# Window attention with a depthwise convolution: P split into halves in its own layout and transposed by DMA in place of TensorE

## What was changed

ScalarE and VectorE now split the normalised P into its float16 halves as it lies (tile ph, in SBUF), and two DMA transposes per row turn these halves into the tile pt that attention reads; TensorE's transposes of P, and the copies out of PSUM, are gone. The attention of row r - 2 moves between the two halves of the Q/K projection of row r; that of an image's last row stays ahead of the rest of the convolution. The loads and stores of images are cut and placed otherwise in the queue, the tile kd has its head halves outermost, so that the spread of K writes whole runs, and the taps are built from row 1 on in place of row 2. The small weights of the taps come in one transfer.

```diff
-        Pn = sb("Pn", [P, PAIRS, KC, 2, DH])
-        pt = sb("pt", [P, 2, 2, ROW], F16)
+        Pn = sb("Pn", [P, PAIRS, KC, 2, T])
+        ph = sb("ph", [P, 2, 2, PAIRS // 2, KC, 2, DH], F16)
+        pt = sb("pt", [P, 2, 2 * PAIRS * KC // 2, P], F16)
...
-        kd = kd_flat[:].rearrange("p (u o e w t) -> p u o e w t", u=2, o=KC, e=2, t=T)
-        kd_rows = kd_flat[:].rearrange("p (u o e t) -> p u o e t", u=2, o=KC, e=2)
+
+        kd = kd_flat[:].rearrange("p (e u o w t) -> p u o e w t", u=2, o=KC, e=2, t=T)
+        kd_rows = kd_flat[:].rearrange("p (e u o t) -> p e u o t", u=2, o=KC, e=2)
...
+        EARLY, LATE = 2 * KC, KC
...
+        def p_split(u, b):
+
+            return ph[:, b, u, :, :, :, 0:T].rearrange("p r o e k -> p (r o e) k")
...
-        TAPS_BY_ROW = (0, 0, 0, 3, 5, 7, 9, 11, TAP_GROUPS)
+        TAPS_BY_ROW = (0, 0, 2, 4, 6, 8, 10, 12, TAP_GROUPS)
...
-        CONV_BEFORE, CONV_BEFORE_LAST = 2, 3
-        LOAD_ROWS = range(3, 7)
+        CONV_BEFORE, CONV_BEFORE_LAST = 3, 3
+        LOAD_ROWS, STORE_ROWS = range(2, 2 + EARLY), range(2 + EARLY, 2 + EARLY + KC)
...
-                    sp.dma_start(kd_rows[p, :, :, e], k[p]).then_inc(k_spread, 16)
+                    sp.dma_start(kd_rows[p, e], k[p]).then_inc(k_spread, 16)
+
+            def turn_p(i, r):
+
+                for b in range(2):
+                    sp.wait_ge(p_lo, i * R2 + 2 * r + b + 1)
+                    if r:
+                        sp.wait_ge(pv_done, i * R1 + r)
+                    sp.dma_start_transpose(pt[:, b], ph[:, b].rearrange("p u r o e k -> p (u r o e k)")).then_inc(
+                        p_turned, 16)
...
-                    if r <= 2:
-                        if i:
-
-                            sp.wait_ge(res_done, (i + 1) * R2)
-                            store(i - 1, r - 1, HALF, N1)
-                    elif i + 1 < B and r in LOAD_ROWS:
-
-                        sp.wait_ge(pv_done, i * R1 + r - 1)
-                        if r == LOAD_ROWS[0]:
-                            sp.wait_ge(stored, i * STORES * 16)
-                        n = PIECES // len(LOAD_ROWS)
-                        load(i + 1, range(n * (r - LOAD_ROWS[0]), n * (r - LOAD_ROWS[0] + 1)))
+                    if i + 1 < B and r in LOAD_ROWS:
+
+                        sp.wait_ge(s_done, i * R2 + 2 * r)
+                        if i and r == LOAD_ROWS[0]:
+
+                            sp.wait_ge(stored, (i * STORES - KC) * 16)
+                        kc, part = divmod(r - LOAD_ROWS[0], 2)
+                        load(i + 1, kc, 0, HALF, (slice(0, WS // 2), slice(WS // 2, WS))[part])
+                    elif i and r in STORE_ROWS:
+
+                        sp.wait_ge(s_done, i * R2 + 2 * r)
+                        store(i - 1, r - STORE_ROWS[0], HALF, N1)
                     if r < N1 or i + 1 < B:
                         spread_k(i, r)
+                    turn_p(i, r - 1)
                 if i + 1 < B:
+                    if i:
+
+                        sp.wait_ge(stored, i * STORES * 16)
+                    for kc in range(KC):
+                        load(i + 1, kc, HALF, N1)
...
+            def attend(i, r):
+
+                pe.wait_ge(p_turned, (i * R1 + r + 1) * 2 * 16)
+                pe.wait_ge(v_lo, i * R2 + 2 * (r + 1))
                 if r:
 
                     pe.wait_ge(o_read, i * R2 + 2 * r)
-                for b in range(2):
-                    pe.wait_ge(p_ready, i * R2 + 2 * r + b + 1)
-                    for p in range(2 * b, 2 * b + 2):
-                        for ob in range(KC):
-                            s = ((p % 2) * KC + ob) * P
-                            m = nc.tensor.transpose(ps[:, OB + b, s:s + P],
-                                                    Pn[:, p, ob].rearrange("p e k -> p (e k)"), ident[:])
-                    m.then_inc(pt_done, 1)
-
-            def attend(i, r):
-
-                pe.wait_ge(pt_lo, i * R2 + 2 * (r + 1))
-                pe.wait_ge(v_lo, i * R2 + 2 * (r + 1))
                 for j in range(N2):
                     for n, (u, v) in enumerate(PASSES):
                         for e, ob in QUARTERS:
                             rows = slice(DH * e, DH * (e + 1))
-                            at = (j // 2 % 2 * KC + ob) * T2 + j % 2 * T
+                            g, at = j // 2 % 2 * KC + ob, j % 2 * DH
                             m = nc.tensor.matmul(ps[DH * ob:DH * (ob + 1), OB + e, j * T:(j + 1) * T],
                                                  v_head(u, r * N2 + j, ob)[rows],
-                                                 pt[rows, v, j // WB, at:at + T],
+                                                 pt[rows, j // WB, v * PAIRS * KC // 2 + g, at:at + T],
                                                  start=(n == 0), stop=(n == NP - 1))
                 m.then_inc(pv_done, 1)
...
+                    if r >= 2:
+                        attend(i, r - 2)
                     if r < N1 or ahead:
                         project_qk(i, r, (2, 3))
                     else:
                         convolve(i, range(before))
-                    transpose_p(i, r - 1)
-                    if i == 0 and r == 1:
-                        transpose_weff()
                     for g in taps_here[1:]:
                         build_taps(r, g)
                     if r < N1:
@@ -692,7 +695,7 @@
                         all_scores(i, r)
                     elif ahead:
                         convolve(i, range(before))
-                    attend(i, r - 1)
+                attend(i, N1 - 1)
...
-            def pt_high(i, r, banks):
-                for b in banks:
-                    act.wait_ge(pt_done, i * R2 + 2 * r + b + 1)
-                    nc.scalar.copy(tokens(pt[:, 0, b]), pt_source(b)).then_inc(pt_hi, 1)
+            def p_high(i, r):
+                for b in range(2):
+                    act.wait_ge(p_ready, i * R2 + 2 * r + b + 1)
+                    if r or i:
+
+                        act.wait_ge(p_turned, (i * R1 + r) * 2 * 16)
+                    nc.scalar.copy(p_split(0, b), Pw[:, b]).then_inc(p_hi, 1)
...
-            def pt_low(i, r, banks):
-                for b in banks:
-                    dve.wait_ge(pt_hi, i * R2 + 2 * r + b + 1)
-                    nc.vector.tensor_tensor(tokens(pt[:, 1, b]), pt_source(b), tokens(pt[:, 0, b]),
-                                            ALU.subtract).then_inc(pt_lo, 1)
+            def p_low(i, r):
+                for b in range(2):
+                    dve.wait_ge(p_hi, i * R2 + 2 * r + b + 1)
+                    nc.vector.tensor_tensor(p_split(1, b), Pw[:, b], p_split(0, b), ALU.subtract).then_inc(p_lo, 1)
...
```

More of the change, by code:

```diff
@@ L17, with window_attention_block @@
 EPS = 1e-5
-def window_attention_block(nc, x, w_qk_t, w_v_t, w_proj_t, bn, attn_w, conv7, conv5, conv3, conv_w, out):
+def window_attention_block(nc, x, w_qk_t, w_v_t, w_proj_t, bn, taps_in, out):
     B, C, HW = x.shape
@@ L130, in window_attention_block @@
         w_in = staged(NQ + NV + 2 * C)
-        w7 = staged(KC * T).rearrange("p (o a b) -> p o a b", a=WS, b=WS)
-        w5 = staged(KC * 25).rearrange("p (o a b) -> p o a b", a=5, b=5)
-        w3 = staged(KC * 9).rearrange("p (o a b) -> p o a b", a=3, b=3)
+        NK = KC * (T + 25 + 9 + 3) + 2
+        k_in = staged(NK)
+        w7 = k_in[:, 0:KC * T].rearrange("p (o a b) -> p o a b", a=WS, b=WS)
+        w5 = k_in[:, KC * T:KC * (T + 25)].rearrange("p (o a b) -> p o a b", a=5, b=5)
+        w3 = k_in[:, KC * (T + 25):KC * (T + 34)].rearrange("p (o a b) -> p o a b", a=3, b=3)
+        cw = k_in[:, KC * (T + 34):KC * (T + 37)].rearrange("p (n o) -> p n o", n=3)
+        aw_in = k_in[:, NK - 2:NK]
         shift_f32 = staged(WS * G2 * WS, T).rearrange("p (c a b) -> p c a b", a=G2, b=WS)
@@ L185, in window_attention_block @@
         p_ready = sem("p_ready")
-        pt_done = sem("pt_done")
-        pt_hi = sem("pt_hi")
-        pt_lo = sem("pt_lo")
+        p_hi = sem("p_hi")
+        p_lo = sem("p_lo")
+        p_turned = sem("p_turned")
         pv_done = sem("pv_done")
@@ L214, in window_attention_block, with rows_of @@
         out_v = out.rearrange("b (k p) n -> b p k n", p=P)
[L216 to L226, removed]
+        def rows_of(t, lo, hi, a=slice(0, WS)):
+            return t.rearrange("p (a i w) -> p a i w", a=WS, i=N1)[:, a, lo:hi]
+        EARLY, LATE = 2 * KC, KC
         def pixels(t, r):
@@ L242, in window_attention_block @@
         TAP_WORDS = (2 * CP * T2 + P - T2) // 2
-        DVE_CLEARS, ACT_CLEARS = TAP_WORDS // 8, TAP_WORDS // 8
+        DVE_CLEARS, ACT_CLEARS = 3 * (TAP_WORDS // 8), 2 * (TAP_WORDS // 8)
         CLEAR = TAP_WORDS // 16
@@ L304, in _, with load @@
         def _(sp):
-            def load(n, pieces):
-                for c in pieces:
-                    sp.dma_start(piece(xb[:, n % 2], c), piece(x_v[n], c)).then_inc(x_loaded, 16)
+            def load(n, kc, lo, hi, a=slice(0, WS)):
```

(96 more changed lines are left out.)

5 lines of the change are left out of this document (removed).

## The program it belongs to

```python
x = (x - bn_mean) * (bn_gamma / sqrt(bn_var + 1e-5)) + bn_beta
xw = x.reshape(B, C, 7, 8, 7, 8).transpose(0, 3, 5, 1, 2, 4)   # 64 windows of 7 x 7 pixels an image
q, k = w_qk @ xw                                               # 4 heads of 64 channels
v = w_v @ xw
attn = softmax(q.T @ k * 64 ** -0.5)                           # 49 x 49 in each window and head
x_spa = attn @ v
xc = x_spa * attn_w + conv3(v) * c3_w + conv5(v) * c5_w + conv7(v) * c7_w + v
out = shortcut + w_proj @ xc
```

## Where the time went without the edit

| what | value |
|---|---|
| time, median of 3 runs | 575.84 us |
| time of the profiled execution | 572.83 us |
| span of its slowest core | 571.0 us (cores 559.3 to 571.0) |
| PE, matmuls | 513.8 us busy, 90% |
| VectorE (DVE) | 395.6 us busy, 69% |
| ScalarE (ACT) | 323.8 us busy, 57% |
| GpSimd (POOL) | 208.7 us busy, 37% |
| chain that ended last | PE 70%, DVE 17%, ACT 6%, issue 4% |

### Its profile

How to read it: one execution, slowest core, us unless ns; L and a number is a source line. 1 busy time by engine, 2 the same in 40 slices (tenths; PEclk the granted TensorE clock), 3 DMA queues, 4 the chain that set the end, 5 groups by cost and what they waited for, 6 DMA issues and landing times.

```text
span 571.0 us, 24298 instructions; the slowest of 8 cores (559.3 to 571.0 us)
## 1 busy us (share of the span) xinstructions
PE 513.8 (90%) x11098; PEld 409.3 (72%) x11098; DVE 395.6 (69%) x738; ACT 323.8 (57%) x581; POOL 208.7 (37%) x214
## 2 busy tenths in 40 slices
PE   4796888889998999988999898999999899997895
PEld 3486766668965778777975676788975787777872
DVE  5665888765697676673598676666588577773595
ACT  6655777775443677664353665674442676752431
POOL 9621333323344345333244334253155333511031
PEclk9977999999999999999999999999999999998898
DMA  7701333211025144311005233421004411120006
GB/s 174 177 20 25 88 88 93 81 32 32 4 72 171 43 125 135 87 32 32 3 30 171 86 88 87 124 81 32 3 2 146 122 49 32 37 54 3 2 1 226
DMA packets 42326, 41.24 MB, mean 72 GB/s; under 512 B 4464, under 2 KB 38768, under 8 KB 42224
## 3 DMA queue, kind: packets, MB, share of 16 engines
q1 hardware_dynamic: 42224, 39.68, 24.7%
HBM read 13.99 MB, written 12.85 MB: 47 GB/s over the span
## 4 chain that ended last, share of the span: by engine, by line
PE 70%; DVE 17%; ACT 6%; issue 4%; POOL 1%; DMA 1%; SPq 0%; POOLq 0%; DVEq 0%; ACTq 0%
PE ps L508 21%; PE ps L526 14%; PE ps L583 9%; PE ps L609 9%; PE ps L551 6%; DVE xb L982 6%; PE ps L570 4%; PE ps L650 4%; DVE O L967 3%; PE ps L628 2%; ACT xf L737 2%; DVE taps L988 2%; ACT taps L794 2%; DVE xc L975 1%; DVE pt L948 1%
## 5 line engine op out<-in xcount | busy, mean ns | idle before, releaser
L508 PE MATMUL ps<-xn,wqk 128*128 128x392 f16 x768 | 139.8, 336 | 1.3 <-DVE wqk L889 1.3
L410 POOL TENSOR_TENSOR Pn<-Pn,rs 128x392 f32<-128x392 f32 x64 | 53.7, 859 | 226.7 <-DVE rs L943 226.7
L508 PEld LDWEIGHTS ps<-xn,wqk 128*128 128x128 f16 x768 | 71.8, 97 | 56.8 <-issue 4.7
L526 PE MATMUL ps<-wv,xn 128*64 128x128 f16 x3072 | 97.0, 225 | 0.1
L526 PEld LDWEIGHTS ps<-wv,xn 128*64 128x64 f16 x3072 | 91.1, 113 | 5.6 <-issue 4.5
L418 POOL TENSOR_TENSOR xc<-O,xc 128x392 f16<-128x392 f32 x47 | 43.3, 935 | 118.4 <-ACT xc L789 118.4
L650 PE MATMUL ps<-xc,wp 128*128 128x392 f16 x384 | 68.9, 329 | 6.2 <-DVE xb L982 5.7
L737 ACT ACTIVATE xf<-xb,bna 128x392 f32<-128x392 f32 x64 | 70.2, 1105 | 4.3 <-DMA xb<-in_x 4.2
L889 DVE SCALAR_TENSOR_TENSOR q<-ps,q 128x392 f16<-128x392 f32 x64 | 34.1, 563 | 51.1 <-ACT q L748 50.1
L763 ACT ACTIVATE Pn<-Pn 128x392 f32<-128x392 f32 x64 | 34.5, 538 | 57.3 <-DVE Pn L934 57.3
L583 PE MATMUL ps<-pt,vc 64*64 64x49 f16 x3072 | 55.5, 217 | 11.4 <-issue 10.0
(11 more groups left out here) (75 smaller groups left out, 697.0 us busy)
## 6 DMA issues: line engine op xcount, KB each, us to landing
kd<-k SPq DMA_DIRECT2D x64, 196.0 KB, 3.3
xb<-in_x SPq DMA_DIRECT2D x24, 392.0 KB, 3.8
out_x<-xb SPq DMA_DIRECT2D x12, 784.0 KB, 5.6
out_x<-xb SPq DMA_DIRECT2D x2, 980.0 KB, 5.6
xb<-in_x SPq DMA_DIRECT2D x2, 784.0 KB, 8.8
xb<-in_x SPq DMA_DIRECT2D x2, 588.0 KB, 9.1
out_x<-xb SPq DMA_DIRECT2D x2, 588.0 KB, 4.4
O<-in_w_qk_t SPq DMA_DIRECT2D x1, 512.0 KB, 6.5
```

What stands on the lines that cost most here:

```text
L410: nc.gpsimd.tensor_tensor(Pw[:, b], Pw[:, b], rs[:, b].unsqueeze(2).broadcast_to([P, N2, T]), ALU.mult).then_inc(p_ready, 1)
L508: m = nc.tensor.matmul(tokens(qk_parts(0, g)[1]), wqk[:, u, kc, h * P:(h + 1) * P], xn[:, v, r % 2, kc, :, 0:T], start=(n == 0 and kc == 0 ...
L526: m = nc.tensor.matmul(ps[DH * e:DH * (e + 1), bank, j % WB * CP:(j % WB + 1) * CP], xn[:, u, r % 2, kc, j], wv[:, v, kc, e], start=(n == ...
```

## Timing with the edit

The edit saved 3.8% of the run time.

The changed kernel takes 553.79 us (median of 4 runs, 552.85 to 555.62) against 575.64 us for the kernel before beside it: a ratio of 0.962, 95% interval 0.9589 to 0.9651, faster by some 22 us. A second comparison gave 554.08 us and a ratio of 0.969 (0.9612 to 0.977). On the slowest core the span fell from 571.0 to 551.1 us.

The account below looks back on a forecast made before the run. The prediction took TensorE to bound the kernel nearly all the time; of 34 + 4 us of transposes and waiting, less late-transpose waits and a first image tied to the taps, about 27 us would be gained: 549 us, range 534 to 588.

Parts of the forecast that it names:

- 34.1 us of busy time and 3.6 us of waiting: TensorE's transposes of P over 32 rows, with the waiting ahead of them; most of this was expected to be kept.
- some waits of attention for late transposes: Attention on TensorE: a loss taken off the 34 + 4 us, given no size of its own.
- busy for two thirds of the time in the forecast: Plain row: VectorE and ScalarE busy for about two thirds of TensorE's some 11 us.
- the room of the DMA transposes: Plain row: some 7 us from P's splits to its attention; the pair lands in about 4 to 7 us.
- The splits count as equal: ScalarE and VectorE: two splitting passes of 392 columns per half, from SBUF not PSUM, counted as equal in cost.
- At the same rate that adds about 10%: DMA queue: 16.8 MB of transposes added to 39.68 MB at 24.7% of DMA time, about 10% more.
- Which fits: DMA queue: the added share of about 10% has room; what matters is latency.
- A first image that stays tied to the chain of the taps: First image: a loss taken off the 34 + 4 us, given no size of its own.
- The other side: DMA transposes: 10 us a pair, attention waits 3 us in each of 32 rows, about 640 us; slower 0.27.

## Afterwards

### Why the prediction was right in direction and in range, and where its sum was off

**Main cause of the outcome.** The kernel became faster because the transposes of P left TensorE, which was busy for 90% of the span and carried 70% of the chain that ended last, and because the taps are prepared earlier. With work equal to the removed transposes put back on TensorE the changed kernel took 569.2 us in place of 554, so that part is worth about 15 us; with the preparation of the taps put back it took 560.0 us, so that part is worth 6 us. Together that is 21 of the 22 us, but whether the two simply add was not shown: both lie to a good part in the first image, which became 10.9 us shorter (median of the cores) and which the two edits made 7.3 and 8.5 us longer again. The layout of kd and the new places of loads and stores were never put back alone.

**The transposes off TensorE: mechanism right, less than half of it kept.** The forecast counted 34.1 us of busy time and 3.6 us of waiting and expected to keep 27 us of it. About 15 were kept. The term that was mis-sized is what it took off, "some waits of attention for late transposes" and a first image held by the taps, some 11 us for both and neither worked out. Two losses of about 12 us each stood in its place. The first, which the forecast does not name, lies in the rows themselves: TensorE's wait ahead of the scores grew from 14.7 to 27.2 us, and a plain row of the second image went from 11.3 to 10.55 us, 0.7 us less where 1.03 us of transposes had left it. VectorE, busy for two thirds of the time in the forecast, is busy for 59.3 of 63.3 us in these rows.

The second lies at the ends of the images. The forecast worked out the room of the DMA transposes for a row that has a next row: 7 us, and 4 to 7 us for the pair to land. There the traces bear it out: a pair landed about 5 us after its first issue, and the attention of a plain row starts without a wait. The last row of each image has no next row. There the attention waits 1.9 to 3.9 us, which makes nearly all of its 11.9 us, and behind the wait TensorE's granted clock is lower (0.86 and 0.93 over the ends of the first two images, 1.00 before); over all four ends, from the convolution's first matmul to its last, the changed kernel takes 72.3 us where it took 60.3 (median of the cores). With the last row's transposes left out and the big loads moved away from that place the kernel took 537.4 us: about 16.5 us less, 13.5 of them from leaving out the transposes once the loads stood later. Between the slowest cores of the two traces, 17.0 us apart, the wait ahead of the attention fell by 10.5 us and the convolution by 5.1 us. As that kernel does less work, this is what a perfect cover would give, not a finished version.

**"The splits count as equal": wrong, and without consequence.** VectorE's half went from 556 ns out of PSUM to 1,379 ns from SBUF, 53 us more of VectorE. It was slow because it ran beside GpSimd's split of x: with GpSimd held back it took 570 ns at the median. The time did not move (554.07 us). The plain rows of the second image gained 0.4 us each and then waited for the spread of K, which in the changed kernel lands 0.1 to 0.8 us before the scores start, so that taking VectorE away soon shows the spread; and the first image became 2.7 us longer (median of the cores), for which no run shows the cause.

**"At the same rate that adds about 10%": wrong by more than a factor of two.** The bytes were right, 16.8 MB, but the share of the DMA engines' time went from 24.7% to 48.0%, with 62,000 packets more. "Which fits" was true of throughput, and the other transfers hardly suffered: a row's spread of K took 4.3 us from issue to landing (median of the rows), 4.1 before. With GpSimd's split held back and the transposes held until K's spread had landed, the wait ahead of the scores fell from 16.4 to 4.9 us, but the attention then waited 32.4 us and the kernel took 567.5 us. Neither order of the two is free.

**"A first image that stays tied to the chain of the taps": wrong in sign.** The first image gained most, 10.9 us of a median core's time; its rows 1 and 2 went from 37.2 to 26.5 us, of which 1.6 us is a row's attention that falls later. The forecast read the new row table of the taps as more of the same chain; it missed that merging them earlier takes two waits of TensorE away (3.0 and 4.5 us in the run that put them back) and the lower clock behind them.

**The other side did not come.** The forecast's rival, a DMA transpose so slow that the attention waits 3 us in every row, needed about 10 us for a pair; waits of about 2 us in some plain rows came only in the run that issued the transposes later, and there the kernel lost 13 us. The errors went both ways: 12 us less from the transposes than counted, 6 us unforeseen from the taps. Unforeseen too, the 10.0 us of stops within the attention of the kernel before are gone; what they were worth was not measured. So 549 us stood near the measured 553.8 us partly by luck.

Open: what the wait, the clock and the stall of instructions at the ends of images would each give back by itself; and why the wait ahead of the scores shrank when the transposes were held back, through a faster spread of K or through TensorE coming later.

### What to carry to other kernels

When work leaves the bounding engine for DMA, work out the time that the result has to land not in the plain row alone but at every place where the pipeline runs out of a next row; there the new latency stands bare, and here TensorE's granted clock was lower behind it (0.86 and 0.93 where it had been 1.00). Look also at what else stands in the queue at that place. When one suspected cause is taken away and the time does not move, read what the engine waits for now before dropping the cause: here a stall of instructions hid behind the wait for the transposes, and in the plain rows K's spread behind a slow VectorE op. And take the time image by image: a sum that nearly fits can hide that one image gained 10.9 us and the other three 1.3 to 3.6 us each.

### What the runs showed of the hardware that was not expected

- A VectorE subtraction with two inputs in SBUF took 570 to 2,046 ns beside GpSimd's work on SBUF, and 555 to 573 ns without it; with one input in PSUM it took 555 to 567 ns throughout, also the 13 of 64 that ran beside GpSimd's work.
- TensorE stopped for 5.8 us within a run of matmuls that waits for nothing, while two loads of 784 KB were in flight, and went on 1.4 us after a block of 16 KB had landed on the instruction queue; with these loads moved away 0.3 us of such stops were left in the attention. The kernel before had 10.0 us of them.
- The 16.8 MB of DMA transposes took nearly as much time of the DMA engines as the other 39.7 MB: 24.7% of 571.0 us without them, 48.0% of 551.1 us with them, so 141 us and some 124 us more. Packets under 512 bytes went from 4,464 to 71,248.
